# Skewing two engines by one block in the first feed-forward of a two-layer gated network

### Which function is being tuned?

```python
xn = _layernorm(x, axis=-1)
s = _L0_attn_ref(xn, ...)
# feed-forward: HIDDEN = 256, INTER = 704
g = jnp.einsum('th,ih->ti', xf, gate_w) * gate_s
u = jnp.einsum('th,ih->ti', xf, up_w) * up_s
hdn = jax.nn.silu(g) * u
out = jnp.einsum('ti,hi->th', hdn, down_w) * down_s
...
x = x + s * _silu(out)
```

### What was edited?

`silu` and `hidden` of block m now come ahead of `hidden_hi` and `hidden_lo` of block m-1, across chunks too. The transposes of the next chunk stand ahead of block 3 where they stood ahead of block 4; their splits still stand at block 4, now behind `silu` or `hidden` of block 4 and the HI or LO part of block 3. The 17 negations, which followed single blocks, are now counted out to blocks 3 to 5 and to the down products (four in chunk 1, four in chunk 2, one in chunk 3), and the four rope tables stand between the scalings of the down products in chunk 2. The last block's HI and LO parts follow the loop. The work and TensorE's matmuls are the same.

```diff
@@ -276,9 +276,7 @@
             for at in range(0, width, step):
                 negated.append((n, slice(at, at + step)))
         neg_done = [sum(1 for m, _ in negated if m <= n) for n in range(len(pieces))]
-        slots = {(0, 4): (0, 1), (0, 5): (1, 2), (1, 0): (2, 3), (1, 1): (3, 4), (1, 2): (4, 5), (1, 3): (5, 6), (1, 4): (6, 7), (1, 5): (7, 8),
-                 (2, 0): (8, 9), (2, 1): (9, 10), (2, 2): (10, 11), (2, 3): (11, 12), (2, 4): (12, 13), (2, 5): (13, 14),
-                 (3, 0): (14, 15), (3, 1): (15, 16), (3, 2): (16, 17)}
+        slots = {(0, 3): 1, (0, 4): 1, (0, 5): 1, (1, "down"): 4, (1, 3): 1, (1, 4): 1, (1, 5): 1, (2, "down"): 4, (2, 3): 1, (2, 4): 1, (3, "down"): 1}
         def run(eng, body):
@@ -393,7 +391,7 @@
                     if not is_first:
                         down(c - 1, TPC)
                     for m in range(AHEAD, NM0):
-                        if m == NM0 - 2 and not is_last:
+                        if m == NM0 - 3 and not is_last:
                             for kd in range(KD):
                                 e.wait_ge(ln.lo, c * KD + (kd + 1))
@@ -426,34 +424,37 @@
                     s.wait_ge(hdn_done, c * NM0 + (m + 1))
                     nc.scalar.activation(hdnT[rows, HI, m, :], hdn[rows, m % 2, :], ACT.Copy).then_inc(hdn_hi, 1)
-                def negate(c, m):
-                    for i in range(*slots.get((c, m), (0, 0))):
-                        n, cols = negated[i]
+                todo = iter(negated)
+                def negate(count):
+                    for _ in range(count):
+                        n, cols = next(todo)
                         s.wait_ge(w_hi[n], 16)
                         nc.scalar.activation(pieces[n][1][:, LO, cols], pieces[n][1][:, HI, cols], ACT.Copy, scale=-1.0).then_inc(w_neg, 1)
                 def body(c, is_first, is_last):
-                    for m in range(AHEAD):
-                        silu(c, m)
+                    silu(c, 0)
+                    if not is_first:
+                        hidden_hi(c - 1, NM0 - 1)
+                    silu(c, 1)
                     if not is_first:
                         for t in range(TPC):
                             down_silu(s, k, c - 1, t)
-                    for m in range(AHEAD):
-                        hidden_hi(c, m)
-                        negate(c, m)
+                            if t < slots.get((c, "down"), 0):
+                                negate(1)
+                    hidden_hi(c, 0)
                     if is_first:
                         s.wait_ge(dn_in, 16)
                         nc.scalar.activation(wdn[:, HI], dn_raw[:, :, :], ACT.Copy).then_inc(dn_hi, 1)
                     for m in range(AHEAD, NM0):
+                        silu(c, m)
+                        hidden_hi(c, m - 1)
                         if m == NM0 - 2 and not is_last:
                             for kd in range(KD):
                                 ln.split_hi(s, c + 1, kd)
-                        silu(c, m)
-                        hidden_hi(c, m)
-                        negate(c, m)
+                        negate(slots.get((c, m), 0))
                 s.wait_ge(half_set, 2)
                 nc.scalar.preload_act_table_set("silu_and_others")
@@ -465,6 +466,7 @@
                 s.wait_ge(gus_in, 16)
                 s.wait_ge(tail_set, 1)
                 run(s, body)
+                hidden_hi(NCH - 1, NM0 - 1)
             @block.vector
             def _(v):
@@ -515,21 +517,24 @@
                                             wrow[:, i, cs].unsqueeze(1).broadcast_to([P, TPB, DH]), ALU.mult).then_inc(rope_done, 1)
                 def body(c, is_first, is_last):
-                    for m in range(AHEAD):
-                        hidden(c, m, is_first)
+                    hidden(c, 0, is_first)
+                    if not is_first:
+                        hidden_lo(c - 1, NM0 - 1)
+                    hidden(c, 1, is_first)
                     if not is_last:
                         ln.normalise(v, c + 1)
                     if not is_first:
                         for t in range(TPC):
                             down_scale(v, k, c - 1, t, k.out_b[t % 2][:, 0:D])
-                    for m in range(AHEAD):
-                        hidden_lo(c, m)
+                            if c == 2:
+                                rope_table(t)
+                    hidden_lo(c, 0)
                     for m in range(AHEAD, NM0):
+                        hidden(c, m, is_first)
+                        hidden_lo(c, m - 1)
                         if m == NM0 - 2 and not is_last:
                             for kd in range(KD):
                                 ln.split_lo(v, c + 1, kd)
-                        hidden(c, m, is_first)
-                        hidden_lo(c, m)
                         if is_first and m == AHEAD:
                             v.wait_ge(dn_hi, 1)
@@ -538,12 +543,9 @@
                             statistics(c + 2)
                         if c == 1 and m == AHEAD:
                             rope_rows()
-                        if c == 2 and m >= AHEAD:
-                            rope_table(m - AHEAD)
                     if is_first:
                         v.wait_ge(const_in, 16 * N_CONST)
                 nc.vector.memset(busy[:, :], 1.0).then_inc(busy_set, 1)
                 nc.vector.memset(hdnT[TAIL:P, :, NPAIR, :], 0.0).then_inc(tail_set, 1)
@@ -559,6 +561,7 @@
                 statistics(1)
                 v.wait_ge(gus_in, 16)
                 run(v, body)
+                hidden_lo(NCH - 1, NM0 - 1)
```

### What did one profiled run look like?

How to read it: one execution, slowest core, us unless ns; L and a number is a source line. 1 busy time by engine, 2 the same in 40 slices (tenths; PEclk the granted TensorE clock), 3 DMA queues, 4 the chain that set the end, 5 groups by cost and what they waited for, 6 DMA issues and landing times. The chain is left out here.

```text
span 655.7 us, 13709 instructions
## 1 busy us (share of the span) xinstructions
PE 595.5 (91%) x4416; PEld 403.5 (62%) x4416; DVE 511.6 (78%) x991; ACT 438.1 (67%) x1577; POOL 425.9 (65%) x407
## 2 busy tenths in 40 slices
PE   8898988769999999999999999999999888888894
PEld 3464554446777777677677677776777635454553
DVE  6746454577888888988988888888888678888787
ACT  3646545567777777778777777777777355848481
POOL 3031001788888888888888888888887143656552
PEclk9998989999999999999999999999999999999998
DMA  9977435011001001001001001001000000010001
GB/s 295 235 127 81 48 33 64 3 24 25 9 17 24 8 16 24 8 16 24 8 16 24 8 16 24 8 16 24 0 16 17 1 9 1 0 33 0 32 1 64
DMA packets 27130, 23.00 MB, mean 35 GB/s; under 512 B 16352, under 2 KB 21984, under 8 KB 26976
## 3 DMA queue, kind: packets, MB, share of 16 engines
q0 software_dynamic: 2880, 8.39, 9.1%
q1 hardware_dynamic: 24224, 14.27, 8.5%
HBM read 22.92 MB, written 2.10 MB: 38 GB/s over the span
## 5 line engine op out<-in xcount | busy, mean ns | idle before, releaser
L1011 POOL TENSOR_TENSOR pr<-pr,rden 128x512 f32<-128x512 f32 x64 | 66.6, 1041 | 50.9 <-DVE rden L919 50.9
L817 ACT ACTIVATE sq<-proj 128x128 bf16<-128x128 f32 x256 | 67.4, 278 | 45.2 <-PE proj L661 45.2
L676 PE MATMUL outb<-wo,cT 128*128 128x256 f16 x768 | 94.4, 273 | 2.3 <-DVE cT L883 2.3
L661 PE MATMUL proj<-wq,xnT 128*128 128x512 f16 x384 | 93.3, 379 | 1.8 <-PEq L288 1.8
L830 ACT ACTIVATE pr<-score_k,nmax 128x128 f32<-128x128 f32 x256 | 91.8, 392 | 3.0 <-DVE nmax L893 3.0
L676 PEld LDWEIGHTS outb<-wo,cT 128*128 128x128 f16 x768 | 74.0, 98 | 23.2 <-DVE cT L883 8.2
L1000 POOL TENSOR_TENSOR m<-m,l1xn 128x512 f32<-128x512 f32 x64 | 81.4, 1272 | 1.8 <-DVE l1xn L872 1.8
L1003 POOL TENSOR_TENSOR m<-m,ss 128x512 f32<-128x512 f32 x64 | 66.6, 1041 | 5.0
L810 ACT ACTIVATE qT<-turn_q 128x512 f16<-128x512 f32 x64 | 38.2, 597 | 42.9 <-PE turn_q L732 42.9
L1001 POOL TENSOR_TENSOR ss<-ss,mhalf 128x4 f32<-128x4 f32 x64 | 65.3, 1020 | 0.0
L830 ACT ACTIVATION_READ_ACCUMULATOR pr<-score_k,nmax 128x1 f32 x256 | 59.5, 232 | 0.0
(11 more groups left out here) (168 smaller groups left out, 1405.1 us busy)
## 6 DMA issues: line engine op xcount, KB each, us to landing
vwin<-vown SPq DMA_DIRECT2D x32, 128.0 KB, 2.2
x_sb<-in_x SPq DMA_DIRECT2D x4, 512.0 KB, 7.7
wq<-in_wq POOLq DMA_DIRECT2D x4, 512.0 KB, 8.8
wo<-in_wo POOLq DMA_DIRECT2D x4, 512.0 KB, 12.3
wf<-in_wf POOLq DMA_DIRECT2D x4, 512.0 KB, 9.2
kT<-kT SPq DMA_DIRECT2D x14, 128.0 KB, 2.7
x<-x_sb SPq DMA_DIRECT2D x3, 512.0 KB, 2.9
gu_raw<-in_wgu SPq DMA_DIRECT2D x2, 512.0 KB, 5.7
```

The lines of the kernel that those rows point to most:

```text
L661: mm = e.matmul(bk[:, :], k.xnT[:, xs, kd, tokens(u)], w[:, ws, kd, cols], start=(kd == 0 and i == 0), stop=(kd == KD - 1 and i == 2))
L676: mm = e.matmul(out_b[u.b][:, 0:D], cT[:, cs, h].rearrange("p w q -> p (w q)"), k.wo[:, ws, u.g * G + h, :], start=(u.g == 0 and h == 0 an ...
L817: r = nc.scalar.activation(sq[:, u.par, h], bk[:, h * DH:(h + 1) * DH], ACT.Square, accum_out=ss[:, u.g, h:h + 1])
L1011: nc.gpsimd.tensor_tensor(pr[:, u.g], pr[:, u.g], rden[:, u.g].unsqueeze(2).broadcast_to([P, 4, P]), ALU.mult).then_inc(normed, 1)
```

### How long did it take before?

| what | value |
|---|---|
| profiled execution | 657.86 us, span 655.7 us |
| PE busy over the span | 595.5 us (91%) |
| DVE, ACT busy over the span | 511.6 us (78%), 438.1 us (67%) |
| mean granted TensorE clock | 0.991 |
| first gate matmul to first projection of attention | 11.50 to 116.50 us |
| PE's first block of chunks 1, 2, 3 starts at | 28.52, 56.35, 84.28 us |
| six matmuls of 512 columns, begin to begin, full clock | 1.29 us |
| down products of a chunk (72 matmuls) | 8.06 us |
| both transposes | 0.98 us |
| ACT: silu, HI part, negation of 1024 columns | 0.69, 0.63, 1.04 us |
| DVE: product, LO part, rope table | 0.74, 0.69, 1.22 us |

### What happened to the run time?

The kernel now needs 0.87% less time.

| | before | changed |
|---|---|---|
| median | 656.97 us (9 runs, 655.77 to 660.77) | 651.95 us (9 runs, 650.09 to 661.63) |
| ratio | | 0.9913, 95% interval 0.9887 to 0.9938 |
| profiled execution | 657.86 us, span 655.7 | 650.09 us, span 647.9 |

The change makes the kernel faster by 0.9%, some 5 to 6 us. The median stands 0.45 us above the forecast range, and the ratio applied to the 656.33 us known at the time gives 650.6, inside it. The centre of the forecast was 647.5 us. One disturbed execution of the changed kernel (661.63 us) is left out of the ratio; without it the median is 651.36 us.

A forecast was written before the change was run, and what follows sets the result against it. It took TensorE, starved by round trips between ScalarE and VectorE, to bound the feed-forward. Its terms over chunks 1 to 3 summed to about 9.5 us, less 1 us for new small waits: 647.5 us, range 644.5 to 651.5.

The forecast's parts named there:

- the ends of the chunks were the bottleneck: Feed-forward, 11.5 to 116.5 us: TensorE sets the time but is starved, standing still 2.65 and 3.00 us ahead of chunks 2 and 3.
- the lower clock behind them: After the stops ahead of chunks 2 and 3: clock 0.61 and 0.50 for some 3 us; gains 2 and 1.7 us.
- its own terms: Each chunk's end: last split after 7.9 us in all, against 6.45 us of TensorE work; stop of about 1.6 us remains.
- the late splits of the next tokens: Chunk ends: block costs ScalarE and VectorE 3.1 to 3.3 us against 2.58 of matmuls, so next chunk's tokens are split late.
- the stop of 1.36 us inside chunk 1's down products: Chunk 1's down products: gain of 1.36 us, since earlier negations let GpSimd reach the scaling sooner.
- its block of 3.1 to 3.3 us for ScalarE: Each feed-forward block: ScalarE waits 0.92 us for VectorE's product, then negates; the pair needs 3.1 to 3.3 us.
- exactly that chain: Each chunk's end: 5.16 us, then product 0.74, LO part 0.69 and two splits 1.3, until the last split is ready.
- The side conditions: Extra negations and rope tables fit in the 8 us of down products; attention starts earlier without any change of its own.

### Why was the prediction right, and where its sum was off?

**The main cause of the measured outcome.** The change shortens the ends of the chunks as forecast, but it also makes VectorE wait for a load at the start of chunk 1, and so the kernel gained 5 to 6 us and not the forecast 9. The changed kernel's ratio to the kernel before was 0.991 in two sets of runs. With the first two weight negations one block later each, and the rest as it was, it was 0.9837, and 5.0 us faster beside it (646.21 against 651.22 us); of the 9.5 us between the two profiles of that set, 6.7 lie in the stretch with the wait. Those 646.21 us are 10.3 under the 656.55 us of the kernel before.

The forecast gave a gain of over 1% a chance of 0.80. The measured 0.87% falls into the part that it gave 0.17, though the interval reaches 1.13%. That the time lies in the range at all is in part luck: 1.2 us came from the hand-over to attention, which was not in the sum, and without them the 650.6 us would be 651.8, outside it.

**That the ends of the chunks were the bottleneck: right.** The forecast put the gain in the stops of 2.65 and 3.00 us ahead of chunks 2 and 3 and in the lower clock behind them. Both stops became 1.40 us. The forecast said 1.6, though its own terms, 7.9 us until the last split less 6.45 us of matmuls, give 1.45. The clock behind both was 1.00 where it had been 0.61 and 0.50. Chunk 1's blocks 2 to 5 gained 1.25 us (forecast 1.1), chunk 2's start 1.67 (2), chunk 2's blocks 2 to 5 gained 1.67 (1.4), chunk 3's start 1.62 (1.7). The last chunk gained 3.25 us where 1.5 to 2 was forecast; 1.2 of that is the hand-over to attention, where TensorE idled 1.75 us before and 0.58 after. The forecast's terms add up to 9.6 to 10.1 us, where it says about 9.5.

One reading was incomplete. The forecast put the stops down to the late splits of the next tokens. In the kernel before, VectorE's splits stood ahead of its product of block 4, which frees the bank that the next chunk's first block takes, and it was this product that ended the stop:

```profile
54.86 0.68 DVE L197 TENSOR_TENSOR xnT<-score_k,xnT 128x512 f16<-128x512 f32 x1
...
55.46 0.74 DVE L482 SCALAR_TENSOR_TENSOR l1xn<-up,gus,sg 128x512 f32<-128x512 f32 x1
```

The last split was done at 55.54 us, the product at 56.20, and TensorE went on at 56.35. In the changed kernel the splits stand behind that product and end the stop themselves. What this exchange alone is worth was not tried.

**That the stop of 1.36 us inside chunk 1's down products would go: this step failed.** The forecast's reason was that earlier negations let GpSimd reach the scaling of the next chunk sooner. Chunk 1's start gained 0.49 us, as forecast (0.5), but the stretch of its down products, where 1.36 was forecast, gained 0.32 us in one profile and lost 5.21 in the other. GpSimd did reach its scaling sooner. But behind the first two negations it also issues transfers, two accumulating ones and then the casts of the last four weight pieces (1.5 MB of float32). The first accumulating one was issued at 25.80 us in one profile and 23.99 in the other, before the change at 30.29; the casts at 29.91 and 28.09, before at 34.01. The 1 MB load of the rope table, then still under way, landed 24.4 and 27.3 us after its issue where it had taken 21.1. VectorE waits at the end of chunk 0 for a count that includes this load. Before the change it arrived there at 34.57 us, after the landing at about 33.1, and did not wait; in the changed kernel it arrived at 32.94 and 31.12 us and waited 3.47 and 7.77. TensorE then stood still for 0.92 and 4.24 us inside the down products, and in the second case ran its next 3 us at a granted clock of 0.50. With the first two negations a block later, VectorE waited 1.85 us and TensorE not at all: chunk 1 up to its down products took 13.09 us for 15.07 before, a gain of 1.98 where the forecast had 1.86 in all, so the forecast's size was that of the kernel without the late landing.

The Trainium skill, on the page DMA: Bandwidth & Descriptors, section "Issuing engines are not separate DMA queues", says that transfers started by different engines end up on the same 16 DMA engines and interleave. The traces agree. Over all eight profiles, the earlier GpSimd's first accumulating transfer was issued, the later the rope load landed, but for 0.1 us between the first two: issued at 30.29, 29.46, 27.59, 26.59, 25.80, 24.10, 23.99 and 23.20 us; load landed 21.1, 21.0, 21.6, 22.5, 24.4, 25.0, 27.3 and 27.4 us after its own issue. The casts follow the same order less closely (34.01, 32.32, 30.45, 31.21, 29.91, 28.21, 28.09 and 28.18 us). Starts of 24.10 and 23.99 us with landings of 25.0 and 27.3 show that the start alone does not set the size. Which of the two kinds of transfer delays the load was not separated. The DMA engines were busy throughout in every one (share 1.03 to 1.07 from 20 to 32 us).

What costs is the wait for this load. With the small load of the down scales on a semaphore of its own, the rope load still landed 25.0 us after its issue, but the 72 down products of chunk 1 ran in one piece and the stretch took 13.09 us. The kernel took 648.22 us (ratio 0.9865, interval 0.9817 to 0.9914), which overlaps the changed kernel's interval, so here the trace is the evidence and not the time.

**What of the change did the work.** The forecast summed the skew (each engine's next block put ahead of the HI and LO parts of the last one), the earlier transposes and the moved negations and rope tables as one. They do not add. With only the negations and rope tables moved, the kernel took 649.5 us (ratio 0.9873), with only the skew and the earlier transposes 649.21 us (0.9858); both together without the late landing reached 0.9837, with intervals that overlap. The skew without the moved work gives the same stretches from chunk 1 on as both together without the late landing, to within 0.1 us (13.09 and 11.5 us by turns), but for 0.6 us at the hand-over to attention. So the moved work adds nothing to the skew inside the feed-forward; its earlier first negations, on top of the skew, brought the late landing (24.4 us and more, with the skew alone 21.0).

The moved work alone does most of the same job in another way. It leaves ScalarE waiting for VectorE in each block (18.4 us in all, before 18.5; in the changed kernel 0.2) but takes away the backlog before the splits, so that the stops ahead of chunks 2 and 3 are 1.10 and 0.78 us. The forecast's own terms hold this: its block of 3.1 to 3.3 us for ScalarE, less the negation of 1.04, is under the 2.58 us of matmuls. So the round trip starves TensorE only together with the negations, and taking away either is enough.

The earlier transposes brought nothing that shows: with them put back the kernel took 650.8 us and kept the stops at the chunks' ends at 1.40 to 1.41 us, since the splits wait for block 4's product and block 3's LO part. The forecast used exactly that chain to size the remaining stop, and could have read from it that moving the transposes was idle.

**The side conditions held.** Four negations and four rope tables fit among the down products of chunk 2, which still take 8.06 us for 72 matmuls. Attention and what follows gained nothing of their own: from attention's start to the end the profiled executions took 539.2 us before, 540.3 and 542.5 changed, and 538.8 to 541.4 in the other kernels.

### What carries over to other kernels?

When a change lets one engine run ahead, list what that engine's progress releases, transfers above all, and look for a wait that so far was always satisfied in time. Here a count of eight loads guarded the use of one small load. Give such a load a semaphore of its own before its neighbours are moved. When an engine pair is slower than the one it feeds, try the reordering and the removal of side work apart: here either alone took nearly the whole gain (ratios 0.9858 and 0.9873, against 0.9837 for both together without the late landing).

### What did the runs show that was not expected?

A slower start went with a shorter stop later. In the first profile of the changed kernel the first six matmuls ran at a granted clock of 0.50 (2.80 us where they took 1.74 before), behind 1.56 us of idle time; in the kernel before, 1.48 us of idle time left the clock at 1.00, and with the skew alone 1.26 us was followed by 0.54. Chunk 0 took 1.37 us longer than in the second profile, but the first accumulating transfer was issued 1.8 us later too, the load landed earlier (36.4 us against 38.9), and the down products stood still 3.3 us less.

Inside the feed-forward, TensorE's stops of 2.29, 2.65, 3.00, 3.46 and 4.24 us were followed by a granted clock of 0.59, 0.61, 0.50, 0.53 and 0.50, and none of its stops of 0.78 to 1.49 us was followed by a lower one. At the kernel's start the length of the stop alone does not tell, as the paragraph above shows. The page TensorE: Matmul & The Clock Gate of the Trainium skill, section "What's actually happening", says that the clock has two levels, 1.2 and 2.4 GHz, and that the number of slow matmuls differs from run to run. The matmuls agree with the two levels: 512 columns start every 0.42 us (a group of six in 2.52 us behind the stop of 3.00) or every 0.215 (1.29 / 6).

TensorE's idle time at the hand-over from the feed-forward to attention was 1.75 us before, 1.19 us in the kernel with the skew alone, and 0.58 to 0.61 us in the others. Why it differs was not tried and stays open.
